# Reordering one unit of work on four engines: scores in the middle of a unit, division later, long GpSimd work later, stores on SyncE

## The chip, the cores and the metric

The kernel runs on one core of a Trainium2 chip. The metric is the device time of one execution in microseconds; the kernel before takes 1916.64 us (median of 3 runs, 1911.25 to 1918.87). Five engines work side by side, each through its own instruction list in order: TensorE (PE in the profile; PEld is its weight load), VectorE (DVE), ScalarE (ACT), GpSimd (POOL) and SyncE (SP, which only issues DMAs here). They meet at semaphores: an instruction raises a counter, another engine waits for a value of it, and everything behind the wait on that engine waits too.

## The reference

Input x is 8 x 512 x 2048 (batch, channel, sequence), a context of the same shape, a mask and two gates. Two gated residual blocks follow one another:

```
x = x + tanh(g_xattn) * attention(layernorm(x), ctx)     # windows of 128 positions, 8 heads of 32 channels
        q, k = Wq xn + bq, Wk xn + bk;  v = Wv ctx + bv;  softmax(q k / sqrt(32)) v;  exact gelu;  Wo . + bo
x = x + tanh(g_ffn) * streams(layernorm(x))              # a row of 2048 is 4 streams of 512
        from 24 logits per row: H_pre, H_post (softmax over 4) and H_res (4x4, 50 Sinkhorn iterations)
        y = (sum_n H_pre[n] x[n]) W_branch;   out[i] = sum_j H_res[i,j] x[j] + H_post[i] y
```

A Sinkhorn iteration scales the rows of a 4x4 matrix to sum one, then its columns, so 50 of them are about 100 steps, each needing the one before.

## The kernel before

**Units and chunks.** The attention is cut into units: one window of 128 positions and one half of the heads (4 heads). Eight units are a chunk (512 positions), 32 units a batch, 256 units the whole. All five engines run the same loop over steps g = -16 to 342; unit g is worked on in steps g, g + 1 and g + 2. In the text, r is the step within a chunk (g mod 8, 0 to 7) and u the step within a batch (g mod 32).

**One unit.** TensorE makes the scores of unit g (`scores`, L713, into the one buffer s_ps); VectorE takes their negative maximum (`maximum`, L1043); TensorE makes the transposed scores minus that maximum (`scores_t`, L727); ScalarE takes the exponential (`exp_scores`, L835); TensorE multiplies with the values and sums (`values`, L741); ScalarE inverts the sum (`inverse_den`, L845); VectorE multiplies (`divide`, L1050). `scores(k)` waits for `maximum(k - 1)`, and `values(k)` for `divide(k - 1)`, since s_ps and av_ps exist once.

**Work banked beside it.** In each step TensorE also makes the matrix products that `banked_at(g)` (L119) lists, into a ring of four PSUM banks: q at r = 0 and 1, k at 2 and 3, v at 4, the attention's output (o) at 5 and 6, transposes at 3 to 5, logits at 6, and for the second block a transpose at 5 (`pre`), the product with W_branch (`branch`) at the end of 6, and `mix` at 7. TensorE's step order is: `scores(g)`, `scores_t(g - 1)`, `values(g - 2)`, all banked products, `branch`.

**The second block.** A batch's Sinkhorn runs in the steps u = 22 to 31 and then 0 to 15, while the next batch's attention runs. A step holds two iterations, thus four halves. A half is a ping-pong: GpSimd multiplies 16 numbers per partition and tile (`scale`, L539, into kp), VectorE sums and inverts (`half_iteration`, L1164: TENSOR_REDUCE at L1173, RECIPROCAL at L1174), and only then can GpSimd start the next one. A batch's output comes in four tiles of 128 rows, one per chunk length. For a tile VectorE adds products of the streams: `add_y` (L1226) at r = 0, `add_stream` (L1213, line L1218) twice at r = 1, 2 and 7 and three times at r = 3, and `make_xpre` (L1202, line L1206) at r = 4, three products; each of the last two reads two tensors in SBUF.

**VectorE's step:** `maximum`, half 0, the low parts of q or k (r = 1 to 4) or the output's read (`read_wo`, r = 6 and 7), `divide`, half 1, the second block's additions and `make_xpre`, half 2, statistics (`stat_b` at r = 2 and 5, `stat_piece` at 1, 5, 6 and 6), half 3.

**GpSimd's step:** scale 0, small statistics, the gelu's low parts (two at r = 4), low parts of x (`split_x`, L456: r = 5, 6, 6, 7), scale 1, `norm_x` (L449: r = 2 to 5), scale 2, low parts of the context (`split_ctx`, L462: r = 0 to 3), `make_diag` (L473: r = 5), scale 3, an accumulating DMA of x (`add_x`, r = 7 and 0), and the two stores of a finished tile (r = 3 and 4).

**SyncE** issues all loads, the copies that stack q and k by heads (12 DMAs each, r = 3 and 5), and the stores of the first block's result.

Of the kernel before, what the change touches and what calls it, by code (L numbers as in the profile page):

```python
# [12 lines left out]
B, D, S = 8, 512, 2048  # L13
# [3 lines left out]
DT = D // P  # L17
# [8 lines left out]
NU = B * UNITS  # L26
# [5 lines left out]
C = S // N  # L32
# [59 lines left out]
def tiles_at(g, k):  # L92

    return [(f, t) for t in range(DT) for f in ffn_at(g, TILE_AT[t] + k)]
# [65 lines left out]
def program(nc, x, ctx4, mask_bc, mask_t, gates, wq_t, bq, wk_t, bk, wv_t, bv, wo_t, bo, wf_t, base,  # L160
            w_branch, ident, stack_i, eye4, out):
    with ExitStack() as ctx:
# [195 lines left out]
        def _(sp):  # L358
# [22 lines left out]
            def load_x1t(f, t):  # L381
# [3 lines left out]
                    sp.wait_ge(out_ready, 2 * (n - 1))  # L385
                sp.dma_start(x1t[n % 2][:], x1dr[f, :, t, :]).then_inc(x1t_loaded[n % 2], 16)

            def stack(G, dst, blocks):
                for r, (src, part) in enumerate(blocks):
                    for h in range(HPT):  # L390
                        sp.dma_start(dst[r * DH:(r + 1) * DH, G % 2, :, h, :],
                                     src[h * DH:(h + 1) * DH, part, :, :]).then_inc(stack_loaded[G % 2], 16)
# [24 lines left out]
            for g in range(FIRST, LAST):  # L417
# [24 lines left out]
                if r == 7 and NC <= G + 4 and G + 3 < NG:  # L442
                    if G > 0:
                        sp.wait_ge(wo_read, DT * G)
                    load_mask(G + 3)

        @block.gpsimd
        def _(pool):
            def norm_x(G, t):  # L449
# [36 lines left out]
            def add_x(G, h):  # L486
                pool.wait_ge(wo_read, DT * G + 2 * h + 2)
                if G:
# [1 line left out]
                b = G // NC  # L490
                pool.dma_start(x1c[:, 2 * h:2 * h + 2, :], xr[b, :, 2 * h:2 * h + 2, cols(G)],
                               accum_op=ALU.add).then_inc(x1_added[h], 16)

            def store(f, t, pair):
                pool.wait_ge(out_ready, f * (2 * DT) + 2 * t + pair + 1)
                half = slice(2 * pair * C, 2 * (pair + 1) * C)
                pool.dma_start(outr[f, t, :, half], otile[:, 2 * pair:2 * pair + 2, :].rearrange("p n c -> p (n c)")  # L497
                               ).then_inc(out_stored[pair], 16)

            cp = Chain(pool, pool_chain)  # L500

# [17 lines left out]
            def stat_b(f, part):  # L519
                r = rb[:, f % 2]  # L520
                if part == 0:
                    pool.wait_ge(mv_b_ready, f + 1)
                    cp.link(nc.gpsimd.tensor_scalar(r[:, 7, :], mv_b[:, :, 0], -1.0, None, ALU.mult))
                    nc.gpsimd.tensor_scalar(r[:, 0, :], mv_b[:, :, 1], LN_EPS, None, ALU.add).then_inc(rs_req, 1)
                elif part == 1:
                    pool.wait_ge(rs_req, 2 * f + 1)
                    pool.wait_ge(rs_done, 4 * f + 2)
                    newton(r[:, 3, :], r[:, 2, :], r[:, 0, :], r[:, 1, :])
                    cp.link(nc.gpsimd.tensor_tensor(r[:, 6, :], r[:, 7, :], r[:, 3, :], ALU.mult))
                    cp.link(nc.gpsimd.tensor_tensor(r[:, 4, :], r[:, 3, :], r[:, 3, :], ALU.mult))  # L530
                    cp.link(nc.gpsimd.tensor_tensor(r[:, 4, :], r[:, 4, :], mv_b[:, :, 1], ALU.mult))
                    nc.gpsimd.tensor_scalar(r[:, 4, :], r[:, 4, :], RMS_EPS, None, ALU.add).then_inc(rs_req, 1)
                else:
                    pool.wait_ge(rs_req, 2 * f + 2)
                    pool.wait_ge(rs_done, 4 * f + 4)
                    newton(r[:, 5, :], r[:, 2, :], r[:, 4, :], r[:, 1, :])
                    nc.gpsimd.tensor_tensor(r[:, 5, :], r[:, 5, :], r[:, 3, :], ALU.mult).then_inc(rb_ready, 1)
# [7 lines left out]
            def scale_at(f, its, part):  # L545
                it, half = its[part // 2], part % 2
                if (it, half) in SCALED:
                    scale(f, it, half)
# [5 lines left out]
            for g in range(FIRST, LAST):  # L554
                G, r = chunk_step(g)
                b, u = divmod(g, UNITS)
                f, its = sink_at(g)
                scale_at(f, its, 0)
                if g >= 0 and u == 17 and b + 1 < B:
                    variance(b + 1)  # L560
                if g >= 0 and u == 18 and b + 1 < B:
                    xstat(b + 1)
                for part in range(3):
                    for ready in ffn_at(g, STAT_AT + 1 + part):
                        stat_b(ready, part)
                if 0 <= G - 1 < NG and r == 4:
                    for et in range(ET):
                        low_gelu(G - 1, et)
                for H, t in at_step(g, -2, LOW_X_AT):
                    split_x(H, t)  # L570
                scale_at(f, its, 1)
                for H, t in at_step(g, -2, NORM_AT):
                    norm_x(H, t)
                scale_at(f, its, 2)
                for H, t in at_step(g, -1, LOW_CTX_AT):
                    split_ctx(H, t)
                for ready, t in tiles_at(g, -1):
                    make_diag(ready, t)
                scale_at(f, its, 3)
                if 0 <= G - 1 < NG and r == 7:  # L580
                    add_x(G - 1, 0)
                if 0 <= G - 2 < NG and r == 0:
                    add_x(G - 2, 1)
                for done, t in tiles_at(g, 5):
                    store(done, t, 0)
                for done, t in tiles_at(g, 6):
                    store(done, t, 1)
            for pair in range(2):
                pool.wait_ge(out_stored[pair], 16 * DT * B)

        @block.tensor
        def _(pe):
# [172 lines left out]
                ins.then_inc(y_full, 1)  # L765

            for g in range(FIRST, LAST):
                if 0 <= g < NU:
                    scores(g)
                if 0 <= g - 1 < NU:  # L770
                    scores_t(g - 1)
                if 0 <= g - 2 < NU:
                    values(g - 2)
                for what in banked_at(g):
                    bank_free(what)
                    if what[0] in "qk":
                        project_x(what)
                    elif what[0] == "v":
                        project_ctx(what)
                    elif what[0] == "o":  # L780
                        output(what)
                    elif what[0] == "t":
                        transpose_x(what)
                    elif what[0] == "lg":
                        logits(what)
                    elif what[0] == "sel":
                        select(what)
                    elif what[0] == "pre":
                        transpose_pre(what)
                    elif what[0] == "mix":  # L790
                        mix(what)
                    else:
                        sum_w(what)
                for f, t in tiles_at(g, 0):
                    branch(f, t)

# [212 lines left out]
        def _(dve):  # L1009
# [247 lines left out]
            for g in range(FIRST, LAST):  # L1257
# [7 lines left out]
                for what in banked_at(g - 1):  # L1265
                    if what[0] in "qk":
                        low_qk(what)
                    elif what[0] == "o":
                        read_wo(what)
                if 0 <= g - 2 < NU:  # L1270
                    divide(g - 2)
                half_at(f, its, 1)
                for k, j in ((1, 1), (3, 2), (4, 3)):
                    for done, t in tiles_at(g, k):
# [5 lines left out]
                        add_stream(done, t, j, (2,))  # L1280
                for done, t in tiles_at(g, -2):
                    make_xpre(done, t)
                half_at(f, its, 2)
                if g == -6:
                    mask_parts()
# [71 lines left out]
```

## Time and profile before

| what | before |
|---|---|
| runs | 1911.25, 1918.87, 1916.64 us; median 1916.64 |
| profiled execution | 1918.8 us, span 1917.0 us |
| TensorE busy | 1458.7 us, 76% of the span |
| VectorE busy | 1346.0 us, 70% |
| ScalarE busy | 943.2 us, 49% |
| GpSimd busy | 995.8 us, 52% |
| DMA | 299.89 MB, mean 156 GB/s; hardware queue 39.8%, software queue 15.1% of 16 engines' span |

Busy time is averaged over stages that differ: until about 390 us there is almost only attention; from 570 to 1580 us attention and the second block run together; the last 336 us hold the second block alone. A timeline row gives the start in us from the span's start, the length in us, engine, source line, operation and tensors. A bracket behind it is the time for which the engine sat idle before that row, and what ended that.

### The profile page before, as it was taken

What the parts mean: (1) busy time and instruction counts of PE and PEld (TensorE: products, weight loads), DVE (VectorE), ACT (ScalarE), POOL (GpSimd) and SP (SyncE); (2) the same over time, 40 slices, a digit from 0 to 9 for tenths busy, and PEclk for the clock granted to TensorE, in tenths of its full rate; (3) what the DMA queues carried; (4) which work ended last, traced back from release to release, by engine and by line L of the source; (5) the groups of instructions that cost most, each with busy time, mean ns of one, the idle gap of its engine ahead of it and who ended that gap; (6) DMA issues with size and microseconds to landing.
All of it is one profiled execution on the core that took longest, in us unless ns stands there. A gap on an engine that the chain in (4) does not pass through costs nothing. (4 is left out here: it accounts for less than half of the span.)

```text
span 1917.0 us, 35771 instructions
## 1 busy us (share of the span) xinstructions
PE 1458.7 (76%) x12548; PEld 880.6 (46%) x12704; DVE 1346.0 (70%) x3486; ACT 943.2 (49%) x1889; POOL 995.8 (52%) x1653
## 2 busy tenths in 40 slices
PE   2777989988988888888888888889888965424244
PEld 0544556555555555555554555555455542211011
DVE  3443445777788878887888788877777777676654
ACT  2355666655655555654656465556555543211011
POOL 4433445556566656665566656666666343433311
PEclk9888999999999999998999999999999977656676
DMA  7455776657666566665666566665555433321122
GB/s 246 138 158 162 202 197 172 174 152 205 181 187 191 160 190 193 182 184 152 178 188 184 162 177 188 190 180 166 158 160 162 122 89 88 88 71 61 44 99 77
DMA packets 173922, 299.89 MB, mean 156 GB/s; under 512 B 23568, under 2 KB 74640, under 8 KB 169648
## 3 DMA queue, kind: packets, MB, share of 16 engines
q1 hardware_dynamic: 147120, 230.48, 39.8%
q0 software_dynamic: 26624, 67.12, 15.1%
q8 instruction: 102, 1.67, 0.3%
q14 instruction: 76, 0.62, 0.1%
HBM read 179.81 MB, written 67.11 MB: 129 GB/s over the span
## 5 line engine op out<-in xcount | busy, mean ns | idle before, releaser
L1173 DVE TENSOR_REDUCE ssum<-kp 128x16 f32<-128x64 f32 x768 | 182.8, 238 | 209.6 <-POOL kp L543 206.9
L842 ACT ACTIVATE probs<-st_ps,key_bias 128x512 f32<-128x512 f32 x256 | 174.2, 681 | 226.6 <-PE st_ps L737 224.1
L543 POOL TENSOR_TENSOR kp<-ke,sv 128x64 f32<-128x64 f32 x376 | 166.7, 443 | 222.9 <-DVE sv L1174 219.5
L543 POOL TENSOR_TENSOR kp<-ke,sa 128x64 f32<-128x64 f32 x392 | 116.3, 297 | 298.0 <-DVE sa L1174 298.0
L1047 DVE TENSOR_REDUCE negm<-s_ps 128x4 bf16<-128x512 f32 x256 | 168.5, 658 | 141.3 <-PE s_ps L723 140.4
L630 PE MATMUL pr<-x_hl,wq 128*128 128x512 bf16 x707 | 175.3, 392 | 44.8 <-POOL x_hl L459 37.7
L644 PE MATMUL pr<-wv,ctx_hl 128*128 128x256 bf16 x1536 | 176.4, 273 | 33.6 <-DVE k_hl L1032 20.2
L657 PE MATMUL pr<-o_sb,wo 128*128 128x512 bf16 x705 | 175.0, 386 | 29.9 <-DVE x1c L1064 26.2
L464 POOL TENSOR_TENSOR ctx_hl<-ctx_raw,ctx_hl 128x512 bf16<-128x512 f32 x128 | 165.4, 1296 | 59.3 <-ACT ctx_hl L804 59.3
L459 POOL TENSOR_TENSOR x_hl<-xc,x_hl 128x512 bf16<-128x512 f32 x128 | 148.0, 1168 | 57.0 <-ACT x_hl L810 56.8
L630 PE MATMUL pr<-x_hl,wk 128*128 128x512 bf16 x736 | 173.7, 386 | 2.1 <-issue 0.5
L644 PEld LDWEIGHTS pr<-wv,ctx_hl 128*128 128x128 bf16 x1536 | 147.5, 98 | 59.0 <-DVE k_hl L1032 25.8
L723 PE MATMUL s_ps<-k_st,q_st 97*128 97x128 bf16 x1024 | 101.8, 222 | 87.1 <-DVE negm L1047 53.9
L735 PE MATMUL st_ps<-q_st,k_st 96*128 96x128 bf16 x1024 | 149.0, 222 | 7.5 <-ACT probs L842 7.5
L723 PEld LDWEIGHTS s_ps<-k_st,q_st 97*128 97x128 bf16 x1024 | 73.4, 98 | 171.3 <-DVE negm L1047 83.0
L701 PE MATMUL pr<-id_sb,xpre 128*128 128x128 f32 x128 | 24.1, 321 | 166.1 <-DVE xpre L1206 166.1
L737 PE MATMUL st_ps<-id_bf,negm 128*128 128x128 bf16 x1024 | 148.4, 222 | 0.0
L750 PE MATMUL av_ps<-probs,v_t 128*32 128x128 f32 x2048 | 111.1, 288 | 45.0 <-DVE o_sb L1055 42.9
L763 PE MATMUL f<-wb,xpt 128*128 128x512 f32 x256 | 136.3, 682 | 5.5 <-ACT xpt L921 5.5
L1055 DVE TENSOR_TENSOR o_sb<-av_ps,rden 128x128 f32<-128x128 f32 x256 | 71.4, 279 | 91.2 <-ACT rden L851 89.5
L657 PEld LDWEIGHTS pr<-o_sb,wo 128*128 128x128 bf16 x768 | 71.9, 99 | 135.7 <-DVE x1c L1064 35.2
L630 PEld LDWEIGHTS pr<-x_hl,wq 128*128 128x128 bf16 x768 | 72.1, 100 | 132.2 <-POOL x_hl L459 37.1
(146 smaller groups left out, 3307.1 us busy)
## 6 DMA issues: line engine op xcount, KB each, us to landing
xs<-in_dram SPq DMA_DIRECT2D x128, 256.0 KB, 6.0
xc<-in_dram SPq DMA_DIRECT2D x32, 1024.0 KB, 6.9
ctx_raw<-in_dram SPq DMA_DIRECT2D x32, 1024.0 KB, 5.5
x1c<-in_dram POOLq DMA_DIRECT2D x64, 512.0 KB, 6.2
x_dram<-x1c SPq DMA_DIRECT2D x32, 1024.0 KB, 5.1
out_dram<-otile POOLq DMA_DIRECT2D x64, 512.0 KB, 3.9
q_st<-q_hl SPq DMA_DIRECT2D x384, 64.0 KB
k_st<-k_hl SPq DMA_DIRECT2D x384, 64.0 KB
```

The source lines that it names most:

```text
L459: nc.gpsimd.tensor_tensor(x_hl[:, G % 2, 1, t, :], xc[:, t, :], x_hl[:, G % 2, 0, t, :], ALU.subtract).then_inc(x_split, 1)
L464: ins = nc.gpsimd.tensor_tensor(ctx_hl[:, 1, t, :], ctx_raw[:, t, :], ctx_hl[:, 0, t, :], ALU.subtract)
L543: nc.gpsimd.tensor_tensor(kp[:], ke[:], v, ALU.mult).then_inc(kp_made, 1)
L630: ins = nc.tensor.matmul(bank(what)[:], w[:, a, t, i * P:(i + 1) * P], x_hl[:, G % 2, m, t, :], start=(t == 0 and a + m == 0), stop=(t == ...
L644: ins = nc.tensor.matmul(bank(what)[:, j * E:(j + 1) * E], ctx_hl[:, a, t, win], wv[:, m, t, :], start=(t == 0 and a + m == 0), stop=(t == ...
L657: ins = nc.tensor.matmul(bank(what)[:], wo[:, a, et, t * P:(t + 1) * P], o_part(G, et, m), start=(et == 0 and a + m == 0), stop=(et == ET ...
L723: ins = nc.tensor.matmul(s_ps[:, h * W:(h + 1) * W], q_st[0:ROWS + 1, G % 2, et, h, win], k_st[0:ROWS + 1, G % 2, et, h, win], start=True, ...
L735: nc.tensor.matmul(part, k_st[0:ROWS, G % 2, et, h, win], q_st[0:ROWS, G % 2, et, h, win], start=True, stop=False)
L737: ins = nc.tensor.matmul(part, negm[:, k % 2, h:h + 1].broadcast_to([P, P]), id_bf[:], start=False, stop=True)
L842: nc.scalar.activation(probs[:, k % 2, :], st_ps[:], ACT.Exp, bias=key_bias[:, b, w:w + 1], scale=SCALE).then_inc(exp_done, 1)
L1047: nc.vector.tensor_reduce(negm[:, k % 2, :], s_ps[:].rearrange("p (h j) -> p h j", h=HPT), AX.X, ALU.max, negate=True).then_inc(max_done, 1)
L1173: cf.link(nc.vector.tensor_reduce(s_t, k, AX.X, ALU.add))
```

## The change

TensorE makes the scores of unit g + 1 behind the first banked product of step g (or behind `values` where nothing is banked). VectorE's `divide` stands behind the additions and `make_xpre`, ahead of half 2. GpSimd's scale 1 moves ahead of the gelu's low parts and `split_x`, and its scale 2 behind `norm_x` and `split_ctx`. The stores of the output move from GpSimd's queue to the end of SyncE's step.

```diff
@@ sync @@
+            def store(f, t, pair):
+                sp.wait_ge(out_ready, f * (2 * DT) + 2 * t + pair + 1)
+                half = slice(2 * pair * C, 2 * (pair + 1) * C)
+                sp.dma_start(outr[f, t, :, half], otile[:, 2 * pair:2 * pair + 2, :].rearrange("p n c -> p (n c)")
+                               ).then_inc(out_stored[pair], 16)
@@ end of SyncE's step (and the same lines taken out of GpSimd's) @@
+                for done, t in tiles_at(g, 5):
+                    store(done, t, 0)
+                for done, t in tiles_at(g, 6):
+                    store(done, t, 1)
+            for pair in range(2):
+                sp.wait_ge(out_stored[pair], 16 * DT * B)
@@ gpsimd @@
+                scale_at(f, its, 1)
                 if 0 <= G - 1 < NG and r == 4:
                     for et in range(ET):
                         low_gelu(G - 1, et)
                 for H, t in at_step(g, -2, LOW_X_AT):
                     split_x(H, t)
-                scale_at(f, its, 1)
                 for H, t in at_step(g, -2, NORM_AT):
                     norm_x(H, t)
-                scale_at(f, its, 2)
                 for H, t in at_step(g, -1, LOW_CTX_AT):
                     split_ctx(H, t)
+                scale_at(f, its, 2)
                 for ready, t in tiles_at(g, -1):
                     make_diag(ready, t)
                 scale_at(f, its, 3)
@@ tensor @@
-                if 0 <= g < NU:
-                    scores(g)
                 if 0 <= g - 1 < NU:
                     scores_t(g - 1)
                 if 0 <= g - 2 < NU:
                     values(g - 2)
-                for what in banked_at(g):
+                made = banked_at(g)
+                for n, what in enumerate(made):
                     bank_free(what)
...
+                    if n == 0 and 0 <= g + 1 < NU:
+                        scores(g + 1)
+                if not made and 0 <= g + 1 < NU:
+                    scores(g + 1)
@@ vector @@
-                if 0 <= g - 2 < NU:
-                    divide(g - 2)
                 half_at(f, its, 1)
                 ...
                 for done, t in tiles_at(g, -2):
                     make_xpre(done, t)
+                if 0 <= g - 2 < NU:
+                    divide(g - 2)
                 half_at(f, its, 2)
```

## Rows read from the trace of the kernel before

**Rows 1.** The page's groups: line, engine, operation; busy us, mean ns; idle before.

```profile
L1055 DVE TENSOR_TENSOR o_sb<-av_ps,rden 128x128 f32<-128x128 f32 x256 | 71.4, 279 | 91.2 <-ACT rden L851 89.5
```

**Rows 2.** VectorE's waits, 570 to 1392 us: total us, times, longest us.

```profile
DVE ssum L1173 <- POOL kp L543: 85.4, 163, 1.2
DVE negm L1047 <- PE s_ps L723: 34.9, 23, 3.6
```

**Rows 3.** TensorE's waits for VectorE's maximum in the same stretch.

```profile
PE s_ps L723 <- DVE negm L1047: 29.2, 46, 1.3
```

**Rows 4.** VectorE's timeline in one chunk (r = 2 to 7), 945 to 978 us.

```profile
945.92 0.25 DVE L1174 RECIPROCAL sa<-ssum 128x16 f32<-128x16 f32 x1
...
948.61 0.20 DVE L1173 TENSOR_REDUCE ssum<-kp 128x16 f32<-128x64 f32 x1
...
951.39 0.25 DVE L1174 RECIPROCAL sa<-ssum 128x16 f32<-128x16 f32 x1
...
952.80 3.01 DVE L1218 SCALAR_TENSOR_TENSOR otile<-x1t_even,cmat,otile 128x512 f32<-128x512 f32 x3
955.74 0.21 DVE L1173 TENSOR_REDUCE ssum<-kp 128x16 f32<-128x64 f32 x1
...
957.89 0.25 DVE L1174 RECIPROCAL sa<-ssum 128x16 f32<-128x16 f32 x1
...
960.09 0.27 DVE L1173 TENSOR_REDUCE ssum<-kp 128x16 f32<-128x64 f32 x1 [1.18 <-POOL kp L543]
...
962.85 0.21 DVE L1173 TENSOR_REDUCE ssum<-kp 128x16 f32<-128x64 f32 x1
...
965.01 0.25 DVE L1174 RECIPROCAL sa<-ssum 128x16 f32<-128x16 f32 x1
...
967.13 0.22 DVE L1173 TENSOR_REDUCE ssum<-kp 128x16 f32<-128x64 f32 x1 [0.48 <-POOL kp L543]
...
969.73 0.26 DVE L1173 TENSOR_REDUCE ssum<-kp 128x16 f32<-128x64 f32 x1 [0.36 <-POOL kp L543]
...
977.05 0.69 DVE L1047 TENSOR_REDUCE negm<-s_ps 128x4 bf16<-128x512 f32 x1 [0.83 <-PE s_ps L723]
```

**Rows 5.** GpSimd's timeline in the same chunk.

```profile
935.38 1.16 POOL L464 TENSOR_TENSOR ctx_hl<-ctx_raw,ctx_hl 128x512 bf16<-128x512 f32 x1
...
946.26 0.30 POOL L543 TENSOR_TENSOR kp<-ke,sa 128x64 f32<-128x64 f32 x1 [0.66 <-DVE sa L1174]
946.55 0.76 POOL L453 TENSOR_SCALAR xc<-xc,ra 128x512 f32<-128x512 f32 x1
...
957.55 2.26 POOL L470 TENSOR_TENSOR o_sb<-g_sb,o_sb 128x512 bf16<-128x512 f32 x2
...
964.67 1.15 POOL L459 TENSOR_TENSOR x_hl<-xc,x_hl 128x512 bf16<-128x512 f32 x1
...
967.09 2.34 POOL L482 TENSOR_SCALAR diag<-id_sb,cmat 128x128 f32<-128x128 f32 x4
```

**Rows 6.** VectorE's timeline at u = 19 (no Sinkhorn there).

```profile
904.35 3.88 DVE L1218 SCALAR_TENSOR_TENSOR otile<-x1t_odd,cmat,otile 128x512 f32<-128x512 f32 x3
```

**Rows 7.** GpSimd's timeline at the same time.

```profile
904.46 3.22 POOL L470 TENSOR_TENSOR o_sb<-g_sb,o_sb 128x512 bf16<-128x512 f32 x2 [2.71 <-ACT o_sb L867]
```

**Rows 8.** VectorE's timeline at u = 3 and 4, 1002 to 1012 us.

```profile
1002.74 3.73 DVE L1218 SCALAR_TENSOR_TENSOR otile<-x1t_odd,cmat,otile 128x512 f32<-128x512 f32 x3
...
1007.62 0.25 DVE L1174 RECIPROCAL sa<-ssum 128x16 f32<-128x16 f32 x1
...
1011.18 0.21 DVE L1173 TENSOR_REDUCE ssum<-kp 128x16 f32<-128x64 f32 x1
```

**Rows 9.** VectorE's timeline in the first Sinkhorn stretch, at r = 2.

```profile
363.37 0.22 DVE L1173 TENSOR_REDUCE ssum<-kp 128x16 f32<-128x64 f32 x1 [0.42 <-POOL kp L543]
```

**Rows 10.** TensorE's longest wait from u = 14 to 22, 859 to 926.3 us.

```profile
PE pr L657 <- DVE x1c L1064: 2.5, 1, 2.5
```

**Rows 11.** Busy time by stretch (u = 15): PE, PEld, DVE, ACT, POOL, granted clock, DMA.

```profile
871.50:883.30 11.80, 11.80 (x69) 8.00 (x68) 7.34 (x23) 1.19 (x3) 4.14 (x8) 0.71 0.62 174
```

More of the change, by code:

```diff
@@ L492, in add_x @@
                                accum_op=ALU.add).then_inc(x1_added[h], 16)
[L494 to L498, printed above, removed]
             cp = Chain(pool, pool_chain)
@@ L583, in _ @@
                     add_x(G - 2, 1)
[L584 to L589, printed above, removed]
         @block.tensor
```

## The prediction

> **What bounds the kernel now.** The page's shares come first, and they mislead: TensorE is the busiest engine, yet over the long middle it waits. So I went to the waits of each engine between 570 and 1392 us (four batches in their regular pattern), and then to the timelines of a chunk. VectorE's largest wait is for GpSimd's product kp, 163 times and 85.4 us; its waits for new scores are fewer, 23 times and 34.9 us [rows 2]. TensorE in turn waits 46 times for VectorE's maximum [rows 3], that is, it has run a whole unit ahead and stands at the next scores until VectorE gets there. Read step by step, VectorE in a chunk under Sinkhorn waits for nobody but GpSimd from r = 0 to 6 and for TensorE once, 0.83 us at the start of r = 7 [rows 4]. There the path is the ping-pong of VectorE and GpSimd with what is queued between its halves; whatever lengthens it lengthens the kernel. Only around u = 14 to 23, where Sinkhorn ends and starts again, is TensorE the late one.
>
> **The change part by part.** I count each step from the end of half 0's reciprocal (0 below), because that releases scale 1, and ask when half 2 can start.
>
> *The next scores in mid-unit.* It adds no work. It takes away VectorE's wait at r = 7. That wait of 0.83 stands where the next instruction would have followed about 0.16 earlier than the last one's end, so some 0.65 a chunk [rows 4], in two chunks of a stretch: -1.3. Where TensorE is late (u = 14 to 23) its products run on; what can vanish of them is its waits. The largest is 2.5 us at the output's second half, because TensorE was a unit ahead and the bank was not read [rows 10]. The new order holds TensorE back earlier (scores g + 1 need maximum g while banked work is still to come), so I take 2.0 of it. Ends: 0 (TensorE is the bound and keeps its work) and 8 (this wait, and TensorE at full clock in u = 15, where it was granted 0.71 over 11.80 us, so up to 3.4 us of it is lost clock [rows 11], and the other waits for VectorE of that stretch, taken as no larger than 2).
>
> *Division later.* 256 instructions, mean 279 ns, of which about 0.2 us shows in the queue [rows 1]. At r = 0 and 5 it stood in the time in which VectorE waited for scale 1 and was free; at r = 0 it now costs 0.2 (0 to 0.3), at r = 5 and 6 a new wait covers it, at r = 1 to 4 and 7 it was and is in the queue. TensorE's next `values` waits for it, but TensorE has that time under Sinkhorn.
>
> *Long GpSimd work between scales 1 and 2.* Scale 1 starts 0.09 after the reciprocal ends (945.92 + 0.25 to 946.26) and takes 0.30, so it is done at 0.39 [rows 4, 5]. In the old order GpSimd served scale 2 as soon as half 1 was done, and split the context under the additions with nobody waiting. In the new one half 2 waits until all of it is through. Uncontended prices: context 1.16, `norm_x` 0.76, the gelu's pair 2.26, `split_x` 1.15, scale 0.30 [rows 5].
>
> To these comes contention. Three additions beside the gelu's pair took 3.88 us, and the pair 3.22 instead of 2.26 [rows 6, 7, 5]. Three beside one context part took 3.01 [rows 4]. So a long GpSimd operation that meets these sums costs VectorE about 0.85 us and itself about 0.45: they take turns. The Trainium skill has the rule, in "SBUF — State Buffer", section "Who interferes with whom": a VectorE instruction with two SBUF inputs and a GpSimd instruction that reads SBUF exclude each other for a whole instruction. The trace agrees in kind (rows 6 and 7); what the rule makes of the time if it is taken strictly is the second rival.
>
> By step, half 2's start after half 0's reciprocal, before and after (VectorE reaches the additions at 952.80 - 951.64 = 1.16 with the division, 0.96 without):
> - r = 2: before 948.61 - 946.17 = 2.44. After: `norm_x` to 1.15, first addition to 1.8, context to 2.85, second addition to 3.5, division 0.2, scale: 3.75. +1.3. Without contention GpSimd is through at 2.61, so 2.64: +0.2.
> - r = 1: the same without `norm_x`, so 0.76 less: +0.5; without contention 0.
> - r = 3: before 955.74 - 951.64 = 4.10, with one turn lost already. After: as r = 2 with a third addition, 4.45: +0.35. Without contention 0.96 + 2.0 + 0.2 = 3.15: -0.95.
> - r = 4: before 962.85 - 958.14 = 4.71, of it 1.18 waiting for scale 1 behind the gelu. That wait goes, and a new one comes behind the pair and `norm_x`, beside three products of `make_xpre`: 0.96, 2.37 for the three, and 0.6, 0.85 and 0.5 for three turns, 0.2: 5.5. +0.8. Without contention 0.39 + 2.26 + 0.76 + 0.30 = 3.7: -0.95.
> - r = 5: no additions to hide behind. GpSimd was never idle here; now it idles until half 0 and only then does 1.15 + 0.76 + 0.30: half 2 at 2.64, before 967.13 - 965.26 = 1.87. Behind it stand the diagonals, 2.34, ahead of scale 3: half 3 at 2.6 + 2.34 + 0.30 = 5.28, before 969.73 - 965.26 = 4.47. +0.8 [rows 4, 5].
> - r = 6 and 7: +0.1 each; the read of the output, which needs no second SBUF tensor, covers.
> - r = 0: only the division's 0.2.
>
> A regular chunk (u = 24 to 31): 0.2 + 0.5 + 1.3 + 0.35 + 0.8 + 0.8 + 0.2 = 4.15. In u = 0 to 7 Sinkhorn pauses at r = 2 and 3: r = 2 costs nothing; at r = 3 the gelu's pair ran early, beside the additions (3.73 us); now it is queued behind scale 1 of the next step. r = 3 wins 1.5, and r = 4, where half 2 came at 1011.18 - 1007.87 = 3.31, goes to 5.5: +2.2 [rows 8]. Sum 0.2 + 0.5 - 1.5 + 2.2 + 0.8 + 0.2 = 2.4. u = 8 to 13 (r = 0 to 5): 3.95. A stretch: 10.5, less 1.3 and 2.0: +7.2. There are five (batches 1 to 5 of the second block); the sixth starts at unit 246, when the long work is nearly over: +36.
>
> The first Sinkhorn stretch (units 54 to 79) has no additions, so no contention, but also nothing to hide behind. At r = 2 half 2 waited 0.42 [rows 9] and came at 1.65 (0.58 low part of q, 0.2, 0.45, 0.42); now 2.64: +1.0. r = 4 and 5 give +0.8 each as GpSimd's sums above set them; the other steps cancel. Three chunks, the middle one with its pause at half of that: 2.6 + 1.5 + 2.6 = +7. The last 336 us have neither units nor long GpSimd work: 0.
>
> *Stores on SyncE.* 64 issues leave GpSimd; where they stood half 0 did not wait, so 0. On SyncE the first waits for additions of r = 2 and stands behind q's 12 copies; the second waits for those of r = 3, and behind it are k's copies, which need a read of r = 4 anyway. Ends -2 and +2 for the last store's path.
>
> **Sum.** 36 + 7 = +43 on the profiled execution of 1918.8 us: 1962. That execution is 2.2 above the median of the runs, which gives 1959.6; I state 1959.
>
> **Rivals.**
> 1. *The long work hides, and the change wins.* If beside the additions neither side is held up in the new phase, the terms are 0.2 + 0 + 0.2 - 0.95 - 0.95 + 0.8 + 0.2 = -0.5 a regular chunk, 0.2 - 1.5 + 0.4 + 0.8 + 0.2 = +0.1 and -0.7 for the others; with -3.3 that is -4.4 a stretch. 5 x -4.4 + 7 = -15: 1901. It decides at a price below about 0.25 us per turn. For: many additions ran beside small scales unharmed. Against: rows 6 and 7.
> 2. *Strict turns.* If each of the scales takes its turn too and every turn costs the whole instruction, r = 0 to 4 cost 0.3, 0.8, 1.5, 0.9, 1.2 and the stretch 11.3: 5 x 11.3 + 7 = +63: 1980. Against: three additions beside one context part lost only one turn (3.01 us).
> 3. *The early scores give more.* If TensorE keeps the upper end of 8 us around u = 14 to 23, the stretch costs 1.2 and the total is +13: 1930. For: the low clock in u = 15 follows a stall. Against: TensorE was less ahead for a reason, VectorE's rate.
> 4. *Nothing shows*, because TensorE's slack and GpSimd's moves cancel: 1917.
>
> **How the numbers follow.** Forecast 0.50, rival 1 0.13, rival 2 0.15, rival 3 0.14, rival 4 0.08. The range 1910 to 1985 leaves out most of rival 1 and little above rival 2. This measurement can't tell less than about 0.5% from no change, here 1907 to 1926. Slower: the forecast, rival 2 and most of rival 3, 0.75. Within 0.5%: rival 4 and some of rival 3, 0.11. Faster: rival 1 and a remainder, 0.14.
>
> **What would show it.** In the changed trace: VectorE's total wait for kp rises in 570 to 1392 us although half 1 no longer waits at r = 4; the waits stand before half 2 at r = 2, 4 and 5; additions and `make_xpre` with lengths near 1.5 us instead of 0.75 become common; the wait for scores at r = 7 is gone; TensorE waits for the maximum in mid-unit. A regular chunk grows by about 3.5 us. Wrong would be: chunks shorter than before, or the gain at u = 14 to 23 larger than 5 us a batch.

## The result: slower by 0.65%, a quarter of the loss forecast

The changed kernel takes 1926.03 us (median of 6 runs, 1923.69 to 1928.95), the kernel before 1914.85 beside it (6 runs, 1911.25 to 1918.87). The ratio is 1.0065, interval 1.0052 to 1.0079: +11 to +12 us. The forecast was +43 and 1959. Direction and range held, the size did not.

### Profile after

The page of the changed kernel: span, busy shares and DMA queues.

```profile
span 1926.8 us, 35933 instructions
PE 1487.4 (77%) x12704; PEld 894.7 (46%) x12704; DVE 1375.8 (71%) x3486; ACT 944.1 (49%) x1889; POOL 963.8 (50%) x1589
q1 hardware_dynamic: 156336, 264.03, 45.1%
q0 software_dynamic: 17408, 33.56, 10.7%
```

VectorE is busy for 29.8 us more than before (1375.8 against 1346.0), although it has the same work. GpSimd is busy for 32 us less; the 64 issues of the stores have left it.

Its waits from 570 to 1392 us (engine, output, line, what ended the wait: total us, times, longest), against [rows 2, 3]:

```profile
DVE ssum L1178 <- POOL kp L550: 79.6, 132, 1.4
PE av_ps L751 <- DVE o_sb L1060: 56.2, 43, 2.4
PE s_ps L724 <- DVE negm L1052: 44.7, 34, 3.0
DVE negm L1052 <- PE s_ps L724: 8.7, 12, 1.4
```

VectorE's wait for kp did not rise, as I had said it would; it fell from 85.4 to 79.6. The time sits in longer instructions instead. VectorE's timeline in the chunk of [rows 4]:

```profile
934.05 0.69 DVE L1052 TENSOR_REDUCE negm<-s_ps 128x4 bf16<-128x512 f32 x1 [1.44 <-PE s_ps L724]
...
941.80 0.25 DVE L1179 RECIPROCAL sa<-ssum 128x16 f32<-128x16 f32 x1
...
943.00 1.80 DVE L1223 SCALAR_TENSOR_TENSOR otile<-x1t_even,cmat,otile 128x512 f32<-128x512 f32 x2
...
945.04 0.21 DVE L1178 TENSOR_REDUCE ssum<-kp 128x16 f32<-128x64 f32 x1
...
947.23 0.25 DVE L1179 RECIPROCAL sa<-ssum 128x16 f32<-128x16 f32 x1
...
948.43 2.28 DVE L1223 SCALAR_TENSOR_TENSOR otile<-x1t_even,cmat,otile 128x512 f32<-128x512 f32 x2
...
950.90 0.22 DVE L1178 TENSOR_REDUCE ssum<-kp 128x16 f32<-128x64 f32 x1
...
960.25 0.25 DVE L1179 RECIPROCAL sa<-ssum 128x16 f32<-128x16 f32 x1
...
961.46 3.84 DVE L1211 SCALAR_TENSOR_TENSOR xpre<-x1t_odd,pre,xpre 128x512 f32<-128x512 f32 x3
...
965.49 0.22 DVE L1178 TENSOR_REDUCE ssum<-kp 128x16 f32<-128x64 f32 x1
...
967.66 0.25 DVE L1179 RECIPROCAL sa<-ssum 128x16 f32<-128x16 f32 x1
...
970.46 0.22 DVE L1178 TENSOR_REDUCE ssum<-kp 128x16 f32<-128x64 f32 x1 [1.43 <-POOL kp L550]
...
973.04 0.26 DVE L1178 TENSOR_REDUCE ssum<-kp 128x16 f32<-128x64 f32 x1 [0.35 <-POOL kp L550]
```

And GpSimd's beside it, against [rows 5]:

```profile
947.85 0.76 POOL L466 TENSOR_SCALAR xc<-xc,ra 128x512 f32<-128x512 f32 x1
948.58 1.58 POOL L477 TENSOR_TENSOR ctx_hl<-ctx_raw,ctx_hl 128x512 bf16<-128x512 f32 x1
950.12 0.75 POOL L550 TENSOR_TENSOR kp<-ke,sv 128x64 f32<-128x64 f32 x1
...
960.84 2.72 POOL L483 TENSOR_TENSOR o_sb<-g_sb,o_sb 128x512 bf16<-128x512 f32 x2
963.56 1.21 POOL L466 TENSOR_SCALAR xc<-xc,ra 128x512 f32<-128x512 f32 x1
964.73 0.73 POOL L550 TENSOR_TENSOR kp<-ke,sv 128x64 f32<-128x64 f32 x1
```

Half 2 after half 0's reciprocal: at r = 1 945.04 - 942.05 = 2.99; at r = 2 950.90 - 947.48 = 3.42 (forecast 3.75, before 2.44); at r = 4 965.49 - 960.50 = 4.99 (5.5; 4.71); at r = 5 970.46 - 967.91 = 2.55 (2.64; 1.87), and half 3 at 5.13 (5.28; 4.47). The steps go as forecast in kind. The three products of `make_xpre`, 2.37 before, take 3.84 beside the gelu's pair and `norm_x`; two additions at r = 2 take 2.28, 1.37 before. The wait at r = 7 is gone, but one of 1.44 stands at the first maximum (934.05).

The window of u = 15, to compare with [rows 11], columns as there:

```profile
874.50:883.90 9.40, 9.40 (x68) 6.42 (x67) 7.83 (x25) 1.19 (x3) 5.48 (x14) 0.84 0.51 170
```

TensorE's granted clock is 0.84 of full speed here (a mean between its levels of 1.2 and 2.4 GHz), 0.71 before, and the step 9.40 us long for 11.80. In batches 2 to 7 (counted from 0) of before it was 8.6 to 11.9 long, now 8.2 in batch 2 and 9.3 in the others, so part of that is scatter of one execution. TensorE's wait of 2.5 us [rows 10] is no longer in its list from 859 to 926.3 us, but two waits for VectorE's maximum now stand there, 4.7 us together, the longest 2.9. Nor is the higher clock general: from unit 86 to unit 246 (five batches) the granted clock was 0.98 before and is 0.96 in the changed kernel.

For the comparisons below I measured every step from one maximum's start to the next and took the mean over batches 3 to 6 (counted from 0) of one profiled execution each. A wait ahead of the maximum of step r + 1 so counts in step r. For the regular chunk (u = 24 to 31), in us against before:

| r | before | forecast | changed | GpSimd order alone | scores + division |
|---|---|---|---|---|---|
| 0 | 6.84 | +0.2 | -0.60 | 0.00 | -0.60 |
| 1 | 6.11 | +0.5 | +0.12 | -0.10 | -0.20 |
| 2 | 5.47 | +1.3 | +1.00 | +1.00 | +0.05 |
| 3 | 6.50 | +0.35 | +0.06 | +0.21 | +0.05 |
| 4 | 7.14 | +0.8 | +0.27 | +0.28 | +0.20 |
| 5 | 5.96 | +0.8 | +0.67 | +0.68 | 0.00 |
| 6 | 6.86 | +0.1 | -1.05 | +1.27 | -1.06 |
| 7 | 5.70 | -0.55 | +0.53 | 0.00 | +1.70 |
| chunk | | +3.5 | +1.00 | +3.34 | +0.14 |

A whole batch grew by 2.0 us (forecast 7.2); the first Sinkhorn stretch, from unit 54 to 86, by 9.5 (forecast 7).

From unit 86 to unit 246 VectorE's stretch grew from 1018.9 to 1030.3 us. In it VectorE is busy 33.4 us longer (820.1 to 853.5); it waits 29.5 us less for TensorE (41.6 to 12.1), 5.5 less for GpSimd (107.8 to 102.3) and 14.9 more for ScalarE (20.9 to 35.8). ScalarE's inverted sum needs TensorE's sums, so both waits can pass a late TensorE on; together they fell by 14.6 us. TensorE's lower clock is thus not what makes the changed kernel slower there.

### The profile page after: what moved, and what is told of

It is laid out like the page before. It is cut to its first block and busy times, and to the rows that moved or that the text cites. A ratio compares the mean times of both kernels' runs of the same rounds, so it can differ in the third digit from the quotient of the medians.

```text
span 1926.8 us, 35933 instructions
## 1 busy us (share of the span) xinstructions
PE 1487.4 (77%) x12704; PEld 894.7 (46%) x12704; DVE 1375.8 (71%) x3486; ACT 944.1 (49%) x1889; POOL 963.8 (50%) x1589
## 5 line engine op out<-in xcount | busy, mean ns | idle before, releaser
L550 POOL TENSOR_TENSOR kp<-ke,sv 128x64 f32<-128x64 f32 x376 | 170.9, 455 | 161.0 <-DVE sv L1179 161.0
L631 PE MATMUL pr<-x_hl,wq 128*128 128x512 bf16 x768 | 187.4, 397 | 36.9 <-POOL x_hl L472 36.9
L631 PE MATMUL pr<-x_hl,wk 128*128 128x512 bf16 x768 | 208.7, 430 | 0.0
L477 POOL TENSOR_TENSOR ctx_hl<-ctx_raw,ctx_hl 128x512 bf16<-128x512 f32 x128 | 159.0, 1246 | 50.7 <-ACT ctx_hl L809 50.7
L658 PE MATMUL pr<-o_sb,wo 128*128 128x512 bf16 x768 | 180.5, 385 | 0.0
L631 PEld LDWEIGHTS pr<-x_hl,wk 128*128 128x128 bf16 x768 | 79.7, 109 | 106.9 <-issue 48.5
```

Source lines behind the costliest of these rows:

```text
L477: ins = nc.gpsimd.tensor_tensor(ctx_hl[:, 1, t, :], ctx_raw[:, t, :], ctx_hl[:, 0, t, :], ALU.subtract)
L550: nc.gpsimd.tensor_tensor(kp[:], ke[:], v, ALU.mult).then_inc(kp_made, 1)
L631: ins = nc.tensor.matmul(bank(what)[:], w[:, a, t, i * P:(i + 1) * P], x_hl[:, G % 2, m, t, :], start=(t == 0 and a + m == 0), stop=(t == ...
L658: ins = nc.tensor.matmul(bank(what)[:], wo[:, a, et, t * P:(t + 1) * P], o_part(G, et, m), start=(et == 0 and a + m == 0), stop=(et == ET ...
```

## Experiments

My theory: the order of GpSimd's work costs (its long reads meet VectorE's additions, or stand ahead of scale 2), the scores give a little, the rest is nothing. Rivals: the scores give much more, or the price of the meeting is no lock but mere queueing. The four parts were run alone first. Ratios are against the kernel before on the same chip.

### The scores alone

```diff
-                if 0 <= g < NU:
-                    scores(g)
...
+                    if n == 0 and 0 <= g + 1 < NU:
+                        scores(g + 1)
```

> The kernel before with TensorE's part alone: scores(g + 1) behind the first banked product of step g; the division, GpSimd's order and the stores as before. Theory A (the GpSimd order costs, the early scores win): VectorE's waits for scores at the ends of r = 6 and of u = 14, 15 and 22 shrink, and the attention-only stretch until unit 54 is some 8 us shorter as in the changed kernel; about -25 us against before (-10 to -40), 0.987. Rival B (TensorE loses the lead of a whole unit, and the loss of the changed kernel is here): +10 us or more, 1.005 or more, with TensorE waiting for the maximum in mid-unit. In this kernel the division is early in VectorE's step and has to wait for values(g - 2), which can eat part of the gain.

Measured: 1945.21 us, ratio 1.0163 (1.0141 to 1.0184): +31. A part that was to win loses more than the whole change. That is rival B, with its sign, TensorE's waits for the maximum; theory A (-25) fell. Its waits, 570 to 1392 us:

```profile
PE s_ps L723 <- DVE negm L1051: 73.3, 52, 3.9
DVE o_sb L1059 <- ACT rden L855: 71.3, 67, 3.4
```

The kernel before waited 15.6 us for `rden` and 29.2 for the maximum there [rows 3]. I read it so: TensorE can no longer run a unit ahead, since scores g + 1 in the middle of its step hold what follows until maximum g. The sums that `inverse_den` needs then come later against VectorE, whose `divide` still stands early. VectorE stops at it, and GpSimd's scales with VectorE.

TensorE's clock has a part in it. In each of the 16 chunks between 570 and 1392 us TensorE stands for 2.9 to 3.9 us at the scores in the middle of r = 3, and the twelve matmuls for k behind them then take 4.4 to 5.3 us. Here at u = 27, with the row of that stretch (columns as in [rows 11]; the granted clock is 0.53), and last the same group in the kernel before, at a clock of 1.00 (eleven of its twelve are on record):

```profile
959.82 0.61 PE L723 MATMUL s_ps<-k_st,q_st 97*128 97x128 bf16 x4 [2.97 <-DVE negm L1051]
960.22 5.16 PE L630 MATMUL pr<-x_hl,wk 128*128 128x512 bf16 x12
959.80:965.40 5.60, 5.58 (x20) 2.40 (x21) 5.01 (x12) 1.23 (x3) 3.92 (x6) 0.53 0.52 107
```

```profile
948.38 2.54 PE L630 MATMUL pr<-x_hl,wk 128*128 128x512 bf16 x11
```

In the two steps behind, r = 4 and 5, stand 34.7 of VectorE's 71.3 us of waits for `rden` (4.8 of 15.6 before). No run separates the stall from the clock that follows it. The first Sinkhorn stretch already costs 12.0 of the 31 us.

### The division alone

```diff
-                    divide(g - 2)          # ahead of half 1
+                    divide(g - 2)          # ahead of half 2
```

> The kernel before with VectorE's part alone: the division behind the additions, ahead of half 2. Theory A: 0.2 us at r = 0 in some 17 chunks, little else: 0 to +5 us, 1.000 to 1.003. Rival C (TensorE, a unit ahead, waits for the late division before values): TensorE's waits for o_sb grow from 23.7 us in the middle stretch to 60 us or more, and where TensorE is the late one the kernel grows by 10 us or more, 1.005 or more.

Measured: 1923.82 us, ratio 1.0050 (1.0029 to 1.0071): +10, as rival C said, with its sign: `values` waits for `divide`, and with the scores still first in the step nothing fills that wait. The first row before was 23.7 us, 36 times.

```profile
PE av_ps L750 <- DVE o_sb L1055: 94.0, 58, 2.8
DVE negm L1047 <- PE s_ps L723: 40.0, 33, 3.5
```

That the 10 us come from this wait is not shown. The profiled execution is the shortest of the nine (1916.06 to 1933.13) and costs only 4.1 us from unit 54 to the last maximum. VectorE's waits for scores and `rden` together, the way by which a late TensorE would reach it, are 44.1 us there, 50.5 before.

### Scores and division together

> The kernel before with early scores and late division, GpSimd's order and stores as before. Alone they cost 1.0163 and 1.0050. Theory A2: together they gain 10 to 20 us, 0.990 to 0.995, since the division no longer waits at the start of VectorE's step for values that TensorE now makes later, and TensorE's scores no longer wait for the end of its step. Rival H (their costs add): 1.02.

Measured: 1905.89 us, ratio 0.9957 (0.9943 to 0.9972): -8, a little short of theory A2's 10 to 20. Two losses of 31 and 10 make a gain of 8. VectorE's wait for `rden` is down to 24.3 us from 71.3, TensorE's for the maximum to 28.6 from 73.3:

```profile
PE av_ps L750 <- DVE o_sb L1059: 55.3, 48, 2.1
PE s_ps L723 <- DVE negm L1051: 28.6, 30, 2.9
DVE o_sb L1059 <- ACT rden L855: 24.3, 17, 5.5
```

The last column of the table shows that under Sinkhorn nothing is won (+0.14 a chunk; what r = 0 and 6 win, r = 7 gives back). The gain is at u = 14 to 23, -1.2 a batch, and -0.3 in u = 0 to 13. In the first Sinkhorn stretch the pair costs 3.0 us.

### The order of GpSimd's work alone

```diff
+                scale_at(f, its, 1)        # ahead of low_gelu and split_x
...
+                scale_at(f, its, 2)        # behind norm_x and split_ctx
```

> The kernel before with GpSimd's new order alone: scale 1 ahead of the gelu's low parts and split_x, scale 2 behind norm_x and split_ctx. Theory A (this is what costs): additions and products of x_pre beside long GpSimd work get longer, half 2 comes later at r = 2, 4 and 5: +25 to +40 us, 1.013 to 1.021. Rival B (the order is neutral because half 1 wins what half 2 loses): within 6 us, 0.997 to 1.003.

Measured: 1952.22 us, ratio 1.0210 (1.0184 to 1.0236): +38, inside theory A. This is the part that costs. Its column shows it at r = 2 and 5 near the forecast, at r = 1, 3 and 4 smaller. At r = 6 there is a cost that I had put at 0.1: VectorE's wait for the scores of the next step.

```profile
DVE negm L1047 <- PE s_ps L723: 47.0, 23, 3.6
```

The waits are 23 as in [rows 2], 12.1 us longer over four batches: 3 us a batch, which are the +1.27, +0.74 and +1.27 at u = 6, 14 and 30. The changed kernel does not have them (8.7 us, 12 times).

### The stores alone

```diff
-                pool.dma_start(outr[f, t, :, half], ...)
+                sp.dma_start(outr[f, t, :, half], ...)
```

> The kernel before with the stores of the output on SyncE alone. Theory A: nothing waits for GpSimd where the stores stood, and SyncE has the time: within 4 us, 0.998 to 1.002. Rival D (the stores' waits on SyncE delay the copies of q and k, or their bytes stand ahead of them in the hardware queue): TensorE waits for the stacked k at chunk starts after 500 us, +10 us or more. Rival E (GpSimd is relieved of 64 issues and waits and Sinkhorn runs faster): -8 us or more.

Measured: 1904.75 us, ratio 0.9947 (0.9927 to 0.9967): -9, where I had counted nothing. That is the size of rival E, but not its mechanism: Sinkhorn does not run faster (-0.03 us in the regular chunk, -0.4 a batch).

### All but GpSimd's order

> The changed kernel with GpSimd's old order (scores in mid-unit, late division and stores on SyncE stay). Theory A2 (GpSimd's order costs its 40 us here too, and what hid it in the changed kernel is that early scores and late division, each a loss alone, are a gain together): about 1885 us, 0.985 of the kernel before (1875 to 1895). Rival F (the GpSimd order costs less in this company, because with TensorE no longer late at r = 6 and 7 half of it was never on the path): 1900 to 1912. Rival G (GpSimd's order is what makes early scores and late division pay): no better than the changed kernel, 1920 or more.

Measured: 1894.45 us, ratio 0.9899 (0.9880 to 0.9918). This is at the upper edge of theory A2 (1875 to 1895). The version is 1.0% faster than the kernel before and 1.6% faster than the changed one. From here to the changed kernel is +31.6 us, so GpSimd's order costs 32 in company and 38 alone. In company a regular chunk grows by 1.73 (r = 1 +0.29, r = 2 +0.94, r = 4 +0.10, r = 5 +0.70, r = 7 -0.32). From unit 86 to unit 246 VectorE is busy 31.1 us longer in the changed kernel (822.4 to 853.5) and waits 6.7 less for TensorE (18.8 to 12.1); the stretch grows by 24.8.

### Scale 2 back ahead of the context

> The changed kernel with scale 2 back ahead of split_ctx (still behind norm_x; scale 1 stays ahead of the gelu's low parts and split_x). Theory A: the steps r = 1 and 2 lose the context part that half 2 waits for: 0.4 and 0.9 us a chunk in some 14 chunks, thus -12 to -18 us against the changed kernel: about 1911, 0.998 of before; r = 4 and 5 stay long. Rival B: no difference to the changed kernel, 1.006.

```diff
+                scale_at(f, its, 2)
                 for H, t in at_step(g, -1, LOW_CTX_AT):
                     split_ctx(H, t)
-                scale_at(f, its, 2)
```

Measured: 1916.70 us, ratio 1.0015 (1.0002 to 1.0029): 9 us below the changed kernel, less than the theory's 12 to 18. The steps at r = 1 and 2 lose their 0.3 and 0.94; u = 16 grows by 1.24. The only difference to the version of the last section is scale 1's place: +22 us, at r = 5 (+0.70) and u = 4 (+3.06, of which u = 3 gives 1.63 back).

### Scale 2 behind the context, scale 1 in its old place

> Scores, division and stores as in the changed kernel; scale 1 stays behind the gelu's and x's low parts, only scale 2 goes behind the context. Theory (the two moves of GpSimd's order cost separately; each long operation that meets VectorE's sums costs a turn): this move cost +9.3 us on top of the other, so here 1894.5 + 9 = about 1904, and half 2 at r = 2 starts about 0.9 us later than without it. Rival 1 (the moves cover each other: with scale 1 late the context no longer meets the sums, or is hidden): 1894 to 1897. Rival 2 (with scale 1 late all waits of the step add up): 1912 or more.

Measured: 1915.28 us, ratio 1.0009 (0.9996 to 1.0022): +21 over the version without any of GpSimd's order. That is the time of rival 2 (1912 or more), not of my theory (1904). The steps are the theory's (+0.30 at r = 1, +0.95 at r = 2, nothing at r = 5), the total is not: 21 and 22 apart make 32 together. The first stretch (unit 54 to 86) costs 3.6 us here, 2.3 with scale 1 moved and 7.6 with both; the regular batches cost 3.4, 4.3, and only 5.3 together. Of the 2.4 us a batch that the two together cost less than their sum, 1.6 stand at u = 16 (it costs 0.4 here, 1.87 with scale 1 moved, 0.63 with both), 1.0 at u = 4 and 0.6 at u = 20. The step r = 7 goes the other way: it gives up to 0.5 back here and 0.1 to 1.0 with scale 1 moved, and no more with both. Single batches scatter widely in these executions (0.7 to 6.6 us here, 0.3 to 7.4 with scale 1 moved, 4.2 to 6.2 with both), so why the sum does not hold stays open.

What each move does to VectorE's instructions does separate, in their means from 570 to 1392 us. Scale 1's move lengthens the products of `make_xpre`, from 0.80 us to 1.21, and leaves the additions of streams at 0.86. Scale 2's lengthens the additions, from 0.86 to 0.95, and `make_xpre` hardly (0.83). The changed kernel has both, 0.95 and 1.20.

### Long GpSimd work that does not read

The changed kernel without the context's and the gelu's low parts: each is replaced by two fills that read nothing and take about as long (1.26 us together for 1.16); all places and scales stay. The code is shortened.

```diff
-                ins = nc.gpsimd.tensor_tensor(ctx_hl[:, 1, t, :], ctx_raw[:, t, :], ctx_hl[:, 0, t, :], ALU.subtract)
+                nc.gpsimd.memset(ctx_hl[:, 1, t, :], 0.0)
+                ins = fill()      # memset(junk[:], 0.0), 128 x 850
```

> The changed kernel in which the low parts of the context and of the gelu are not computed: each subtraction is replaced by two fills that read nothing, of about the same length together (512 and 850 columns; 1.1 to 1.3 us if a fill costs what the first one shows per column), so the result is another. Theory A (two engines exclude each other over what both read): the additions at r = 1 to 3 and the first two products of x_pre at r = 4 fall back to 0.66 to 0.79 us each, beside norm_x alone they stay longer, and r = 1, 2 and 4 get 0.4 to 1.5 us shorter. Rival I (any GpSimd instruction slows them, reading or not): lengths as in the changed kernel.

Measured: 1881.95 us in a single run, beside 1913.93 (23 runs of the kernel before). Its span is 46.7 us below the changed kernel's. VectorE's timeline at r = 2 and r = 4 of the same chunk, then GpSimd's at r = 4:

```profile
928.80 1.38 DVE L1236 SCALAR_TENSOR_TENSOR otile<-x1t_even,cmat,otile 128x512 f32<-128x512 f32 x2
...
940.32 2.23 DVE L1224 SCALAR_TENSOR_TENSOR xpre<-x1t_odd,pre,xpre 128x512 f32<-128x512 f32 x3
...
943.49 0.22 DVE L1191 TENSOR_REDUCE ssum<-kp 128x16 f32<-128x64 f32 x1 [0.74 <-POOL kp L563]
```

```profile
939.69 0.53 POOL L496 MEMSET o_sb<- 128x512 bf16 x1
940.15 0.81 POOL L484 MEMSET junk<- 128x850 bf16 x1
940.90 0.53 POOL L496 MEMSET o_sb<- 128x512 bf16 x1
941.37 0.81 POOL L484 MEMSET junk<- 128x850 bf16 x1
942.16 1.03 POOL L469 TENSOR_SCALAR xc<-xc,ra 128x512 f32<-128x512 f32 x1
```

The same three products take 2.23 beside 2.5 us of fills, and took 3.84 beside the subtractions; two additions take 1.38 and took 2.28. From 570 to 1392 us, the groups of the changed kernel and of this one:

```profile
L1223 DVE SCALAR_TENSOR_TENSOR otile<-x1t_even,cmat,otile 128x512 f32<-128x512 f32 x72 | 67.5, 963 | 0.6
L1223 DVE SCALAR_TENSOR_TENSOR otile<-x1t_odd,cmat,otile 128x512 f32<-128x512 f32 x72 | 65.2, 932 | 0.7
```

```profile
L1236 DVE SCALAR_TENSOR_TENSOR otile<-x1t_odd,cmat,otile 128x512 f32<-128x512 f32 x79 | 58.6, 768 | 0.8
L1236 DVE SCALAR_TENSOR_TENSOR otile<-x1t_even,cmat,otile 128x512 f32<-128x512 f32 x72 | 51.7, 745 | 0.6
```

The products of `make_xpre` fall from 1.20 to 0.83 in the mean there. So it is what GpSimd reads, not how long it is busy, that lengthens VectorE's sums. The Trainium skill says this in "SBUF — State Buffer", section "Who interferes with whom": a VectorE instruction with two SBUF inputs contends with a GpSimd instruction that reads SBUF, "not with one that only writes it". The trace agrees (0.76 us an addition in the mean with the fills, 0.95 with the subtractions). Mere queueing falls as the rival for these sums: the queue is as it was, yet the steps at r = 2, 3 and 4 are 0.7 to 1.0 us shorter.

Queueing does keep its own part. Against the version without GpSimd's order, the steps at r = 1 and 2 cost 0.0 and 0.16 with the fills, 0.30 and 0.95 with the subtractions; but r = 5, where VectorE has no sum of two SBUF tensors, costs 0.7 with either. That is 2.1 of the 5.3 us a batch.

### One gelu part on either side of scale 1

The version with all but GpSimd's order, with one of the gelu's two parts moved behind scale 1.

```diff
-                    for et in range(ET):
-                        low_gelu(G - 1, et)
+                    low_gelu(G - 1, 0)
                 ...
                 scale_at(f, its, 1)
+                if 0 <= G - 1 < NG and r == 4:
+                    low_gelu(G - 1, 1)
```

> As the kernel with scores, division and stores moved and the old GpSimd order, but of the gelu's two low parts at r = 4 one stays ahead of scale 1 and the other goes behind it, ahead of norm_x. Theory (cost lies where a long operation meets make_xpre's three sums): half 1 wins about 1.1 us at r = 4, half 2 then waits behind the second part, norm_x and one or two turns and loses 0.8 to 1.6; 26 such steps: between -8 and +12, 1887 to 1906, middle 1896. Rival 1 (two short gaps hide both parts): 26 x -1.1 = -28, 1866. Rival 2 (turns are lost as with scale 1 moved whole, +22): 1910 or more.

Measured: 1892.09 us, ratio 0.9890 (0.9864 to 0.9915): inside the theory's range, 4 us below its middle. The interval overlaps that of the version it starts from (0.9899, 0.9880 to 0.9918), so no gain is shown. VectorE at r = 4:

```profile
948.46 0.27 DVE L1179 TENSOR_REDUCE ssum<-kp 128x16 f32<-128x64 f32 x1 [0.26 <-POOL kp L550]
...
948.93 3.13 DVE L1212 SCALAR_TENSOR_TENSOR xpre<-x1t_odd,pre,xpre 128x512 f32<-128x512 f32 x3
```

The wait for scale 1 falls from 1.38 to 0.26, and `make_xpre` grows from 2.36 to 3.13: 1.12 won, 0.77 lost to one turn. The step gets 0.35 shorter in each chunk where Sinkhorn runs through, but u = 3 and 4 together get 0.64 longer, and a batch stays as it was (+0.1).

### Only the last batch's stores on SyncE

> Scores and division as in the changed kernel, old GpSimd order; only the stores of the last batch go to SyncE, those of the other seven stay on GpSimd. With all stores on SyncE the same kernel was 11.4 us shorter. Theory (the gain stands at the end of the kernel, where the last store's issue on GpSimd and its landing are on the path): most of what the end shows, 3 to 4 us: 1905.9 - 3.5 = about 1902. Rival 1 (the end is all of it): 1895. Rival 2 (the gain is in the regular steps, the issue of a store delaying the next scale): 1905.

```diff
+                for done, t in tiles_at(g, 5):      # SyncE; 6 likewise
+                    if done == B - 1:
+                        store(done, t, 0)
```

Measured: 1904.28 us, ratio 0.9947 (0.9927 to 0.9968), 1.6 below scores and division alone, whose interval it overlaps. That lies between the theory (1902) and rival 2 (1905); rival 1 fell. The end, for stores on GpSimd (scores and division) and here:

```profile
1895.48 5.10 DVE L1222 SCALAR_TENSOR_TENSOR otile<-x1t_odd,cmat,otile 128x512 f32<-128x512 f32 x7
...
1900.88 0.53 POOL L497 DMA_DIRECT2D out_dram<-otile  x1 [1.65 <-DVE otile L1222]
```

```profile
1894.17 5.10 DVE L1244 SCALAR_TENSOR_TENSOR otile<-x1t_odd,cmat,otile 128x512 f32<-128x512 f32 x7
...
1897.06 2.57 SPq L392 DMA_DIRECT2D out_dram<-otile  x2
```

From VectorE's last sum to the end of the span it is 1906.0 - 1900.58 = 5.4 us with GpSimd and 1902.4 - 1899.27 = 3.1 with SyncE; before and after the change 5.4 and 3.1 too, and so in all five profiled executions of kernels whose last store GpSimd issues and in the eight whose last store SyncE issues. The last store is worth 2.3 us, more than my bound of 2. The other 9 of the 11.4 us between the two versions come from the stores of the earlier batches. In the traces of the two versions they are not spread over the steps at which a store is issued. Of the 12.3 us between them 4.7 stand behind the last maximum, with the 2.3 of the end. Most of the rest sits in single batches: at u = 19 and 21, at u = 16 in either direction, and at u = 31 in three of five, where a step has one of two lengths (7.27 or 6.08), by whether VectorE waits 1.44 or 0.36 for scores. What sets which, I did not find out.

## Why the prediction was right and wrong

Measured one on top of the other: scores and division -8, stores -11.4, GpSimd's order +31.6, together +12. Forecast: -16.5, 0 and +59.5 (of this, 3 are the division's 0.2 at r = 0). Of the 31 us between forecast and result, 28 lie in GpSimd's order and 11 in the stores; the scores took 8.5 less away than forecast.

**GpSimd's order: the mechanism was right, the term was mis-sized.** The step that failed is the sum of 10.5 us a stretch: a batch costs 5.3. The 7 for the first stretch held, at 7.6 in company, as summed from r = 2, 4 and 5 without additions. By part of a batch, u = 24 to 31 cost 1.7 for 4.15, u = 0 to 7 1.2 for 2.4, u = 8 to 13 2.3 for 3.95, and the rest 0.15 for 0. By step: r = 5 +0.70 for 0.8, u = 3 and 4 together about +1.1 for +0.7 (against the version without the order), r = 2 +0.94 for 1.3, r = 1 +0.30 for 0.5. The numbers furthest off are r = 4 (+0.10 for 0.8) and r = 3 (0 for 0.35). At r = 4 I gave three turns (0.6, 0.85 and 0.5). `make_xpre` took 3.84 for 2.37, which is 1.47, less than two turns of the price that I had read from [rows 6, 7], and the wait for scale 1 that it replaces was 1.38 by then, not 1.18. And at r = 7 I forecast a loss where VectorE's wait for scores gives 0.1 to 1.0 us back: an engine slowed by one partner waits less for the other. My premise "whatever lengthens it lengthens the kernel" took each delay of half 2 as lost time in full. What r = 7 gives back is 2.1 us a batch; most of the rest of the gap is in the prices of the turns.

**Scores: the sign holds only with the division, and the term is half.** I priced the edits one by one; the run of each alone shows that neither could stand alone. For scores and division by themselves the term "takes away VectorE's wait at r = 7", -1.3 a stretch, failed: the 0.83 went, and VectorE waits up to 1.44 ahead of r = 0 instead. In the changed kernel GpSimd's order gives part of that back, and r = 6 and 7 together are 0.5 shorter. The 2.0 taken for u = 14 to 23 came out at 1.2 without the other parts and at 2.1 in the changed kernel, though in a stretch where single steps of before scatter by 3 us. I left the division's wait on TensorE's side at nothing ("TensorE has that time under Sinkhorn"); with the old order of scores those waits grew from 23.7 to 94.0 us and the run was 10 us slower, but that the one makes the other is not shown.

**Stores.** Valued at nothing between -2 and +2, they gave 9 to 11. Of these, 2.3 are shown, at the end of the kernel. The cause of the rest stays open; part of it shows as shorter waits of VectorE for scores in single batches. With scores and division moved, the granted clock from unit 86 to 246 is 0.96 with the stores on GpSimd and 0.97 with them on SyncE, which no run separates from the rest.

**First 333 us.** The changed kernel was 7.9 us ahead of the profiled execution of before when Sinkhorn starts, but so was every other version (5.9 to 11.3), those too that change nothing there. That execution (1918.8) lies 5 us above the median of 23 runs (1913.9). It is not the change.

**Rivals.** Rival 1 fell: the long work hides little, because it takes turns. Rival 2 (strict turns) is nearer than I gave it in kind: scale 2 takes 0.73 to 0.75 where it meets a sum, 0.30 elsewhere. But it does so in the kernel before too (0.65 to 0.72 at r = 1 to 4; 443 ns in the mean over all there, 455 now), so it adds almost nothing. Rival 3 ended at nearly the right time (1930), by a route that no run supports: u = 14 to 23 gave 1.2 a batch without the other parts and 2.1 in the changed kernel, not 8.

## What to carry to other kernels

When a reorder has several parts, price the pairs that share a semaphore as one edit: here moving the scores costs 31 us, moving the division 10, and both together win 8. When a long GpSimd operation is to hide behind VectorE's work, look first at what VectorE's work reads: beside sums of two SBUF tensors it costs VectorE about 0.75 us a meeting and hides little (1.47 us of longer sums for a wait of 1.38 with both gelu parts, 0.77 for 1.12 with one). Beside work of VectorE that reads PSUM neither was longer. In the kernel before, `add_y` at r = 0 took 0.66 us a product beside the context part, which took its 1.16 [rows 5, first row]:

```profile
934.96 2.63 DVE L1231 SCALAR_TENSOR_TENSOR otile<-f,post,otile 128x512 f32<-128x512 f32 x4
```

So such a gap looks like the better place for it; no run moved the work there.

A cost found in one ping-pong is worth less in total wherever the slowed engine would have waited for a third one.

## Not expected of the hardware

- GpSimd fills (0.53 and 0.81 us) beside VectorE's two-input sums left three products of `make_xpre` at 2.23 us; subtractions of about the same length made them 3.84.
- Even the short product kp is held up: 0.73 to 0.75 us for 0.30 when it meets such a sum.
- A last store issued by GpSimd ends the kernel 5.4 us behind the last sum, one issued by SyncE 3.1, for the same 512 KB.
- Behind a stall of 3 us TensorE's twelve matmuls for k ran at a granted clock of 0.53 and took 5.2 us for 2.8.
